# Fourteen dense tiles per batch at columns read from the data, and 36 gathered tiles ahead of the first period, in a graph network layer

### What is the reference?

```python
h = relu(layernorm(x))
msg = relu(h[src] @ W1a.T) @ W1b.T
sums = segment_sum(msg, dst)
cnt = segment_sum(ones, dst)
agg = layer_norm(sums / maximum(cnt, 1), ln1_g, ln1_b)
fx = layer_norm(h + (h - agg) * w, ln2_g, ln2_b)
out = x + relu(concat([fx, agg], 1) @ W2a.T) @ W2b.T
```

### Which lines change?

A batch holds 14 dense tiles. A tile's block no longer stands at fixed columns: it is copied to the column where its first destination falls within the batch, plus its place in the batch, which ScalarE reads into registers (blocks that overlap are copied in order, and `spot` puts columns back by `pos`, which VectorE now finds by comparisons). 36 gathered tiles come first, and the parting of the table and the first batch's builds are spread over their ticks. Then come 32 periods of 50 tiles and 25 gathered tiles. The buffer of blocks is zeroed first. A batch's matmuls use 128 of 136 columns, where 120 were. 64 raw tiles remain of 71. The check that the data fit the layout is written anew.

```diff
-DN = 10
+DN = 14
 DWIN = 12
-DCOL = DN * DWIN
+DCOL = 128
+STRIDE = 136
+NPRE = 6
+RAWS = 71
...
-    NP = ET // PER
-    REST = ET - NP * PER
-    NS = NP * NCH + 1
+    PRE = NPRE * CH
+    NP = (ET - PRE) // PER
+    REST = ET - PRE - NP * PER
+    NM = NPRE + NP * NCH
+    NS = NM + -(-REST // CH)
...
-    NRAW = 2 * NP - 1
+    NRAW = min(RAWS, 2 * NP)
...
+    build_tick = {b: (PRE - 1) * b // DN for b in range(DN)}
     for b in range(DN, NBUILD):
         half, j = b // DN - 1, b % DN
-        build_tick[b] = HALF * half + (1 + int(1.7 * j) if half < 2 * NP - 2 else j)
+        build_tick[b] = PRE + HALF * half + 1 + int(1.2 * j)
...
+    convert_at = {(PRE - 1) * b // NB: b for b in range(NB)}
...
-                last = nc.tensor.matmul(psD, A[:, int(h), hi - HIS[h][0], :], parts[:, hi, 0:3 * D + 1],
+                last = nc.tensor.matmul(psD, A[:, int(h), hi - HIS[h][0], 0:DCOL], parts[:, hi, 0:3 * D + 1],
...
-                for b in range(DN):
-                    build(b)
                 for p in range(TICKS_ALL):
...
+            def columns_of(batch):
+                return nc.values_load_multi_w_load_instructions(
+                    off_i[0:1, batch * DN:(batch + 1) * DN], engines=[mybir.EngineType.Activation],
+                    min_val=0, max_val=STRIDE - DWIN, skip_runtime_bounds_check_because="the flag says that they are in range")[1]
+
-            def take_block(b):
+            def take_block(b, at):
...
+                elif j == 0:
+                    act.wait_ge(a_zero, h + 1)
-                nc.scalar.copy(A[:, h, 0:2 * n, j * DWIN:(j + 1) * DWIN].rearrange("p (b i) c -> p b i c", b=2),
+                nc.scalar.copy(A[:, h, 0:2 * n, ds(at, DWIN)].rearrange("p (b i) c -> p b i c", b=2),
...
+                    if p in convert_at:
+                        b = convert_at[p]
+                        behind = b + 1 < NB and covered(b + 1) <= b
+                        if behind:
+                            high_part(b + 1)
+                        mid_part(b)
                     if p in build_at:
-                        take_block(build_at[p])
+                        batch, h, j = build_of(build_at[p])
+                        if h == 0 and j == 0:
+                            columns = columns_of(batch)
+                        take_block(build_at[p], columns[j])
...
-                for b in range(NB):
-                    if b < DN:
-                        ready_block(b)
-                    rest_of(b)
-                    if b and covered(b) < b:
-                        low_part(b - 1)
-                    if b + 1 == NB or covered(b + 1) > b:
-                        low_part(b)
+                part_sources()
+                find_places()
...
                     if p + 1 in build_at:
                         ready_block(build_at[p + 1])
+                    if p in convert_at:
+                        b = convert_at[p]
+                        rest_of(b)
+                        if b and covered(b) < b:
+                            low_part(b - 1)
+                        if b + 1 == NB or covered(b + 1) > b:
+                            low_part(b)
```

More of the change, by code:

```diff
@@ L53, in gnn_kernel, with chunk_period, begins, raw_of @@
     HIS = ((0, HI), (HI, NT))
-    END = NP * TICKS + REST
-    assert D == P and NT % BATCH == 0 and NB % 2 == 0 and 0 < REST <= CH and TAIL and EB * P >= ET
+    END = PRE + NP * TICKS + REST
+    assert D == P and NT % BATCH == 0 and NB % 2 == 0 and 0 < REST and TAIL and EB * P >= ET
     assert all((b - a) % 2 == 0 and (b - a) // 2 * DWIN <= 512 for a, b in HIS)
     def chunk_first(s):
-        return s // NCH * PER + DN + s % NCH * CH if s < NP * NCH else NP * PER
-    def chunk_tiles(s):
-        return CH if s < NP * NCH else REST
-    def is_raw(s, k):
-        return s < NP * NCH - 1 and s % (NCH // 2) == NCH // 2 - 1 and k == CH - 1
+        if s < NPRE:
+            return s * CH
+        if s < NM:
+            return PRE + (s - NPRE) // NCH * PER + DN + (s - NPRE) % NCH * CH
+        return PRE + NP * PER + (s - NM) * CH
+    def chunk_tiles(s):
+        return min(CH, ET - chunk_first(s))
+    def chunk_period(s):
+        return max(s - NPRE, 0) // NCH
+    def begins(r):
+        return PRE + TICKS * r
+    def raw_of(s, k):
+        g, last = divmod(s - NPRE, NCH // 2)
+        return g if last == NCH // 2 - 1 and k == CH - 1 and 0 <= g < NRAW else None
+    def raw_tile(g):
+        return PRE + g // 2 * PER + DN + CH * (NCH // 2) * (g % 2 + 1) - 1
     fills, filled = {}, {}
@@ L71, in gnn_kernel @@
         for k in range(chunk_tiles(s)):
-            if not is_raw(s, k):
+            if raw_of(s, k) is None:
                 fills[s % 4, k] = fills.get((s % 4, k), 0) + 1
@@ L85, in settled @@
         return t
-    done = [settled(r * PER) for r in range(NP)]
+    done = [0] + [settled(PRE + r * PER) for r in range(1, NP + 1)]
     origin = [t * P for t in done]
     added, order = {}, 1
[L92 to L97, removed]
+    for s in range(NS):
+        order += 1
+        added["chunk", s] = order
+        if s >= NPRE and (s - NPRE) % NCH == NCH - 1 and s < NM:
@@ L98, in gnn_kernel @@
             order += 1
[L99 to L102, removed]
+            added["dense", chunk_period(s)] = order
             order += 2
-    start, lane, turn = [0] * NT, [t % 2 for t in range(NT)], [t // 2 + 1 for t in range(NT)]
+    start, lane, turn = [0] * NT, [t % 2 for t in range(NT)], [0] * NT
     for r in range(NP - 1):
         fresh = range(done[r], done[r + 1])
+        assert len(fresh) <= 4, (r, len(fresh))
@@ L109, in gnn_kernel @@
         for i, t in enumerate(fresh):
[L110 to L114, removed]
-    TICKS_ALL = start[NT - 1] + 16
+            start[t] = begins(r + 1) + 5 + i * (9 if len(fresh) > 2 else 14)
@@ new lines, in gnn_kernel @@
+    T_LAST = begins(NP)
+    free = [start[t] + 15 for t in range(done[NP - 1] - 2, done[NP - 1])]
+    free = dict(zip((done[NP - 1] % 2, 1 - done[NP - 1] % 2), free)) | {2: T_LAST, 3: T_LAST}
+    after = {}
+    for t in range(done[NP - 1], NT):
+        after[t] = T_LAST + 5
+        if t >= done[NP]:
+            s = next((s for s in range(NM, NS) if settled(chunk_first(s) + chunk_tiles(s)) > t), NS - 1)
+            after[t] = max(after[t], min(T_LAST + CH * (s + 1 - NM), END) - 1)
+        lane[t] = min(free, key=lambda q: (max(free[q], after[t]), -q))
+        start[t] = max(free[lane[t]], after[t], start[t - 1] + 2)
+        free[lane[t]] = start[t] + 15
@@ L117, in nodes_at @@
+    TICKS_ALL = start[NT - 1] + 16
+    before = [None] * NT
+    for t in range(NT):
+        turn[t] = lane[:t + 1].count(lane[t])
+        before[t] = max((i for i in range(t) if lane[i] == lane[t]), default=None)
+        assert before[t] is None or start[t] >= start[before[t]] + 15
+        assert t == 0 or start[t] > start[t - 1]
     def nodes_at(p):
@@ L120, in sums_after @@
     def sums_after(t):
-        if t < NT - 4:
-            r = next(r for r in range(NP) if done[r + 1] > t)
+        r = next((r for r in range(NP) if done[r + 1] > t), NP)
+        if r < NP:
             return added["dense", r], r % 2, origin[r]
-        s = {NT - 4: NCH * (NP - 1) + 3, NT - 3: NCH * (NP - 1) + 3, NT - 2: NS - 2, NT - 1: NS - 1}[t]
-        assert t == NT - 1 or settled(chunk_first(s) + CH) > t
-        return max(added["dense", NP - 1], added["chunk", s]), (NP - 1) % 2, origin[NP - 1]
+        s = next((s for s in range(NM, NS) if settled(chunk_first(s) + chunk_tiles(s)) > t), NS - 1)
+        return added["chunk", s], NP % 2, origin[NP]
     def build_of(b):
@@ L132, in gnn_kernel @@
     NBUILD = 2 * DN * NP
-    build_tick = {}
+    build_tick = {b: (PRE - 1) * b // DN for b in range(DN)}
     for b in range(DN, NBUILD):
         half, j = b // DN - 1, b % DN
-        build_tick[b] = HALF * half + (1 + int(1.7 * j) if half < 2 * NP - 2 else j)
+        build_tick[b] = PRE + HALF * half + 1 + int(1.2 * j)
     build_at = {p: b for b, p in build_tick.items()}
     def applies_at(p):
[L140 to L147, removed]
+        r, o = (p - PRE) // TICKS, (p - PRE) % TICKS
+        if 0 <= r < NP and 2 <= o < HALF:
+            i, n = o - 2, HALF - 2
+            return r, range(HI * i // n, HI * (i + 1) // n)
+        if 0 <= r < NP and o >= HALF:
+            i, n = o - HALF, HALF
+            return r, range(HI + (NT - HI) * i // n, HI + (NT - HI) * (i + 1) // n)
         return r, range(0)
+    convert_at = {(PRE - 1) * b // NB: b for b in range(NB)}
     def covered(b):
@@ L213, in gnn_kernel @@
         hTb = part(blocks, 2 * BATCH * D, 2, BATCH * P)
-        RB = HI * DCOL - 2 * BATCH * D
+        RB = HI * STRIDE - 2 * BATCH * D
         rb = part(blocks, RB, 2, BATCH * D)
         iota_f = blocks[:, RB:RB + NT * DWIN]
-        parted = part(blocks, 0, NP, DN).bitcast(I32)
-        pick = blocks[0:1, ND:ND + DN * (DCOL + DWIN)]
+        parted = part(blocks, 4 * BATCH * D, NP, DN).bitcast(I32)
```

(163 more changed lines are left out.)

76 lines of the change are left out of this document (30 added, 46 removed).

### Where does the old version spend its time?

The page is one execution under the profiler, slowest core; times in us unless marked ns, Lnnn a source line. Parts: engine busy times, 40 slices in busy tenths (PEclk is TensorE's granted clock), DMA queues, the critical chain, the costliest instruction groups (busy, mean ns, idle before and its releaser), DMA issues.

```text
span 1710.5 us, 32190 instructions
## 1 busy us (share of the span) xinstructions
PE 1467.1 (86%) x10284; PEld 1227.5 (72%) x10284; DVE 1091.1 (64%) x3755; ACT 804.6 (47%) x1845; POOL 1263.3 (74%) x1310
## 2 busy tenths in 40 slices
PE   4625999998898989998899899988999998999897
PEld 3514887777777777777777777777777777777776
DVE  5796666666566666666666666666666666666554
ACT  4835454444444444444444444444444444444442
POOL 7764777777777777777777777777777777777773
PEclk9956999999999999999999999999999999999997
DMA  8711222222222222222222222222222222222221
GB/s 222 220 45 26 55 61 60 63 61 60 59 63 61 58 63 62 59 61 63 58 63 62 61 59 62 62 60 61 63 62 60 63 63 59 62 63 62 57 60 47
DMA packets 101548, 115.03 MB, mean 67 GB/s; under 512 B 26566, under 2 KB 80570, under 8 KB 101386
## 3 DMA queue, kind: packets, MB, share of 16 engines
q0 software_dynamic: 41632, 85.35, 19.4%
q1 hardware_dynamic: 59754, 27.67, 5.9%
HBM read 100.10 MB, written 12.82 MB: 66 GB/s over the span
## 4 chain that ended last, share of the span: by engine, by line
POOL 63%; issue 20%; PE 9%; DVE 6%; ACT 1%; DMA 0%; DVEq 0%; SPq 0%; ACTq 0%
POOL gh L479 63%; PE ps L649 3%; PE ps L537 1%; PE ps L637 1%; PE ps L625 1%; DVE blocks L1061 1%; DVE mem L1100 1%; DVE mem L1096 1%; PE ps L528 0%; DVE st L1032 0%; ACT blocks L803 0%; DMA gh<-in_src_dram 0%; ACT mem L790 0%; PE ps L511 0%; DVE ones_hot L1111 0%
## 5 line engine op out<-in xcount | busy, mean ns | idle before, releaser
L479 POOL DMA_INDIRECT gh<-messages,idx x1230 | 1190.2, 968 | 402.6 <-issue 381.3
L649 PE MATMUL ps<-mem,blocks 128*120 128x385 bf16 x3528 | 778.2, 327 | 0.0
L803 ACT CAST blocks<-ps 128x600 bf16<-128x600 f32 (+1 forms) x720 | 466.6, 648 | 636.1 <-PE ps L637 631.1
L625 PEld LDWEIGHTS ps<-gh 128*128 128x128 f32 x2602 | 430.7, 191 | 184.7 <-DMA gh<-messages,idx 159.1
L625 PE MATMUL ps<-gh 128*128 128x64 f32 x2602 | 473.0, 264 | 71.5 <-DMA gh<-messages,idx 68.4
L649 PEld LDWEIGHTS ps<-mem,blocks 128*120 128x120 bf16 x3528 | 439.2, 134 | 53.5
L637 PE MATMUL ps<-ones_hot 128*128 128x300 bf16 (+1 forms) x1440 | 302.1, 292 | 110.2 <-DVE ones_hot L1111 66.1
L1111 DVE TENSOR_SCALAR ones_hot<-iota_r,key_high 128x600 bf16<-128x600 f16 (+1 forms) x720 | 270.6, 380 | 14.0 <-PE ps L637 13.9
L637 PEld LDWEIGHTS ps<-ones_hot 128*128 128x128 bf16 x1440 | 120.6, 105 | 151.8 <-DVE ones_hot L1111 107.3
L1132 DVE TENSOR_TENSOR nodes<-nodes,ps 128x128 f32 x217 | 62.5, 288 | 210.0 <-PE ps L625 191.2
L1124 DVE TENSOR_REDUCE hot_sum<-gh 128x64 f32<-128x384 f32 (+1 forms) x217 | 172.7, 796 | 1.8 <-issue 0.4
(11 more groups left out here) (184 smaller groups left out, 1635.2 us busy)
## 6 DMA issues: line engine op xcount, KB each, us to landing
gh<-messages,idx POOLq DMA_INDIRECT x1230, 2.5
nodes<-in_x_dram SPq DMA_DIRECT2D x95, 64.0 KB
out_dram<-nodes SPq DMA_DIRECT2D x95, 64.0 KB
mem<-in_x_dram SPq DMA_DIRECT2D x13, 448.0 KB
messages<-mem SPq DMA_DIRECT2D x12, 448.0 KB, 3.4
mem<-in_x_dram,idx POOLq DMA_INDIRECT x61
messages<-blocks SPq DMA_DIRECT2D x2, 448.0 KB, 3.1
gh<-in_src_dram SPq DMA_DIRECT2D x1, 768.0 KB
```

The lines of the kernel that those rows point to most:

```text
L479: return nc.gpsimd.indirect_dma_start(out=gat[:, s % 4, k * D:(k + 1) * D], out_offset=None, in_=table, in_offset=bass.IndirectOffsetOnAxi ...
L625: last = nc.tensor.matmul(psS[s % 2], gat[:, s % 4, k * D:(k + 1) * D], hot[:, s % 4, k, :], start=k == 0, stop=k == n - 1)
L649: last = nc.tensor.matmul(psD, A[:, int(h), hi - HIS[h][0], :], parts[:, hi, 0:3 * D + 1], start=hi == 0, stop=hi == NT - 1)
L803: nc.scalar.copy(A[:, h, 0:2 * n, j * DWIN:(j + 1) * DWIN].rearrange("p (b i) c -> p b i c", b=2), psA[:, :, 0:n * DWIN].rearrange("p b (i ...
```

### How fast was the old version?

| | before |
|---|---|
| time, median of three runs | 1709.42 us |
| the profiled execution's own time | 1712.35 us |
| its span | 1710.5 us |
| TensorE matmuls busy | 1467.1 us, 86% |
| GpSimd busy | 1263.3 us, 74% |
| VectorE busy | 1091.1 us, 64% |
| ScalarE busy | 804.6 us, 47% |
| chain that ended last | GpSimd 63%, issue 20%, TensorE 9%, VectorE 6% |

### What was predicted before the run?

The prediction took GpSimd's gathers to bound the kernel, with TensorE close behind: 1607 us at the gathers' pace, plus 16 us for imperfect overlap and 7 us for the first tiles, gave 1630 us, between 1592 and 1700 us.

### Did it help?

The edit cost 1.2% of the run time.

| | before | after |
|---|---|---|
| time, median of four runs each | 1708.88 us | 1730.06 us |
| ratio, 95% interval | | 1.0115 (1.0093 to 1.0138) |
| span of the profiled execution | 1710.5 us | 1728.6 us |
| chain: GpSimd and issue | 63%, 20% | 3%, 8% |
| chain: TensorE, VectorE, ScalarE | 9%, 6%, 1% | 54%, 16%, 13% |

The account below looks back on a forecast made before the run.

Parts of the forecast that it names:

- 81 gathers go, 103 us off the path, 1607 us at the gather's pace alone: On GpSimd, 81 fewer gathers at 1.266 us each take off 103 us, leaving about 1607 us.
- TensorE comes to some 43 us of work in a period, as long as the gathers: Eight more builds add 3.4 us to TensorE's 38.7 us per period; with 0.3 node tiles more, some 43 us.
- Half a microsecond per period for two engines at equal load, 16 us: Estimated allowance for imperfect overlap of two in-order engines at equal load: half a microsecond per period, 16 us in all.
- Copies grow by 5.2 us on ScalarE, which has room: Eight more block copies per period at 0.65 us each add 5.2 us on ScalarE, which was said to have room.
- Seven microseconds for the 36 first tiles: The 36 first tiles share VectorE with the conversion of the table, taken as 7 us.
- The strongest way to a slower kernel: ScalarE's fourteen column loads per period take 9.4 us, some 5 hidden; 136 us more, 1766 us; any slowdown over 0.5%: 0.13.

### Why was the prediction wrong?

The prediction was 1630 us, from 1592 to 1700 us; measured were 1730.06 us, outside the range and on the other side.

The main cause: the gathers no longer set the end. A period of 34 gathers grew from 42.85 to 47.57 us, because TensorE and ScalarE, each working in a fixed order, now wait for each other in 28 builds per period instead of 20, and ScalarE stands still once per batch to load fourteen column numbers. With the first batch's column numbers used for all batches and half of each block left uncopied the kernel took 1608.19 us, and the chain of waits was GpSimd's again (57%, and 19% issue). So 122 of the measured 1730 us are this waiting.

- "81 gathers go, 103 us off the path, 1607 us at the gather's pace alone": right in mechanism and size. The kernel with the waiting taken out reached 1608.19 us, 101 us under the 1709.14 us before. Even in the slower kernel the gathers are fewer; they only stopped being what ends last. The source view shows the gathers of the kernel before and of the one with the waiting taken out: one per 1.289 us from the first start to the last in both.

```profile
L479 POOL DMA_INDIRECT gh<-messages,idx x1230: 940/944/2152, 104.5 to 1688.3; - x176
L517 POOL DMA_INDIRECT gh<-messages,idx x1149: 940/944/3707, 107.8 to 1587.1; - x192
```

- "TensorE comes to some 43 us of work in a period, as long as the gathers": near. Busy for 175.2 of 200 us, it worked 0.876 x 47.57 = 41.7 us in a period.
- "Half a microsecond per period for two engines at equal load, 16 us": this is the step that failed, together with the loads of the column numbers, which the sum put at nothing. Both together measured 47.57 - 43.51 = 4.06 us per period, and 122 us in all. With the columns loaded once 2.64 us of the 4.06 went, and the other 1.42 us when half of each block was left uncopied as well. The term was guessed from busy times, which do not say how long TensorE must stand still. In the trace after its builds wait 32.7 us in 400 for copies and 14.4 us for VectorE's one-hot matrices, 3.9 and 1.7 us in a period; with 41.7 us of work that makes 47.3 of the 47.57 us. With the waiting taken out the waits for copies are 7.1 us in 400, 0.8 in a period, those for VectorE are not shorter (21.6 us), and the gathers set the pace. So the loss was in the waits for ScalarE.
- "Copies grow by 5.2 us on ScalarE, which has room": wrong. ScalarE was busy for only 111 of 200 us, but TensorE waits for some of the copies, so their length counts whatever room there is: with copies of 467 ns instead of 684 the kernel took 1650.17 us, 80 us less.
- "Seven microseconds for the 36 first tiles": not where the loss is. The periods begin some 25 us later, but with 36 tiles done, and in the kernel with the waiting taken out the gathers start only 3.3 us later and then keep the same pace.
- The strongest way to a slower kernel named one of the two causes, with wrong sizes. Fourteen loads were put at 9.4 us with 5 hidden; they took about 1.3 us in every second batch and 3.1 us in the others, and nothing of that was hidden. Loading once took 83 us off.

What one load costs shows in the single periods, measured from one making of `spot` (once per period, at the same tick) to the next; the third to the thirtieth of them are taken:

| kernel and kind of period | periods | mean length |
|---|---|---|
| columns loaded once | 28 | 44.89 us |
| after, load of about 1.3 us | 14 | 46.29 us |
| after, load of about 3.1 us, clock unchanged | 1 | 48.11 us |
| after, load of about 3.1 us, clock falls | 13 | 49.00 us |
| load moved ahead, 1.2 us | 14 | 46.14 us |
| load moved ahead, 3.0 us, clock unchanged | 5 | 48.09 us |
| load moved ahead, 3.0 us, clock falls | 9 | 49.38 us |

A load costs its own length: 1.4 us for the short kind, 3.2 us for the long one. The fall of the clock adds 0.9 to 1.3 us. It came in 13 of 28 periods, so of the 2.64 us per period it makes about half a microsecond (an estimate from these rows), and the rest is the wait. In the stretch shown TensorE waited 2.28 us behind a long load, and in the next 4 us, at 0.57 of the clock in the mean (its two levels are 2.4 and 1.2 GHz), a group of three matmuls of an apply took 1.05 us instead of 0.66. The Trainium skill, "TensorE: Matmul & The Clock Gate", section "What's actually happening", says that the throttled state is the default and that activity releases it; the trace agrees, 0.57 behind the wait and 1.00 again once TensorE worked without a break.

Moving the load did not help: placed three ticks earlier, it stood before a step of the nodes for which TensorE waited 1.81 us, and the kernel took 1728.44 us. Single loads of 0.278 us, 28 in a period, gave 1683.0 us, with no loss of clock in the middle. Left open: what a second PSUM buffer for the blocks would give, and what a kernel would take in which all loads are of the short kind; neither was tried.

### What carries over to other kernels?

Busy shares do not say that two in-order engines can share the added work: add to the fuller engine's work its waits for the other, and compare the sum with the period (here 41.7 + 3.9 + 1.7 = 47.3 of 47.57 us). The cycle of build and copy alone would not have warned: 28 times 1.34 us are 37.5 us, less than the gathers' 43. A register load between such steps counted in full, above all as one long piece, so it should be made rarer or smaller, and tried by leaving it out first. When a change takes work off the engine that ends last, price what ends last then; here the gain of 101 us was real and was given back to the next chain.

### What did the runs show of the hardware?

One load of fourteen registers from SBUF on ScalarE took 1.25 to 1.42 us in every second batch and 3.02 to 3.18 us in the others, 0.1 or 0.22 us per number; a load of one took 0.278 us. The two kinds alternate in the same way in the kernels with the load moved ahead (1.21 to 1.24 and 3.00 to 3.05 us) and with half of each block copied (1.24 to 1.37 and 3.05 to 3.18 us). The batches' numbers begin 56 bytes apart, so where they begin could be the cause; no run shows it. The Trainium skill, "Runtime: NRT & Kernel Launch", section "Instruction fetch mechanics", gives about 200 ns per register; the longer kind comes near it, the shorter takes half. By itself that figure would have made 2.8 us of the fourteen (an estimate), nearer than the 9.4 us of the prediction.

In the middle of the kernel after, TensorE's granted clock fell to its lower level behind 13 of the 14 waits of 2.2 to 2.7 us for a long load, and not behind one of 2.27 us. With the load moved ahead it fell in 9 of the 14 periods with a long load. With the columns loaded once, or one by one, these waits are gone and the clock stayed at 1.00 over 1000 to 1200 us.
